# Value bias moved from TensorE's projection to GpSimd's attention work, and the router's slot and weight sums spread over the first twelve head projections

## The chip, the cores and the metric

The kernel runs on one core of a Trainium2 chip. The metric is the device time in microseconds of one execution. Engines are called PE (TensorE), DVE (VectorE), ACT (ScalarE), POOL (GpSimd) and SP (SyncE, which here only issues transfers).

## The reference

A layer of attention and a layer of routed experts read the same normalized rows, and the second one gates the first. T is 2048 rows, C is 512.

```python
xn = _layernorm(x, axis=-1)
q = (xn @ Wq + bq).reshape(B, T, H, HD)      # 16 heads of 128
k = (xn @ Wk + bk).reshape(B, T, HKV, HD)    # 4 heads
v = (xn @ Wv + bv).reshape(B, T, HKV, HD)    # 4 heads
q, k = _rope(q, cos, sin), _rope(k, cos, sin)
wei = softmax(where(mask, q @ k^T * scale, -inf))
s = (wei @ v) @ Wo + bo
scores = sqrt(softplus(xn @ gate_w.T))       # 32 experts
_, topk_idx = top_k(scores + bias, 6)
topk_w = scores[topk_idx] / sum * 1.5
# each row goes to slot (position among its expert's rows) of 6 experts, capacity 192
routed = sum over 6 of w_slot * expert(row)
g = _silu(routed + shared)
return x + s * g
```

## The kernel before

Every fp32 product is made of three matmuls on rounded parts: a value is split into a high part and the low rest, and `three_passes` (lines 77 to 79) multiplies high by high, high by low and low by high.

**Stage one** is `project`. Each engine has its own program; they meet only at semaphores. On PE the order is fixed by the list `FRONT` and the code behind it: for each group of four row tiles the transposes (line 549), one tile of values (three of them early, `EARLY_V`) and the router's logits; then the logits are turned back, and the other 13 value tiles follow, tiles 3 to 15. Between tile 13 and tile 14 PE runs `positions`, two matmuls that need `sel_ready` from DVE. A value tile is 12 matmuls and then one matmul of two rows (line 576) that adds the value bias, held as a rounded part and a rest in `bv_parts`. POOL makes these parts at the start from a copy of the bias that ACT's queue loads. In the same time DVE computes the router: top 6 of 32, six one-hot masks `hot(k)` of 128x512, the running counts (line 475 is the last), then for each of the six choices its weight (lines 478 and 479) and its slot (lines 486 and 487), and the integer slots `scat` (line 488). With `scat`, POOL issues 96 indirect transfers that scatter row numbers into the table `slot_token`; behind them in POOL's order stand the splits of the shared expert's weights (lines 253 and 257, eight operations of 128x512, then 260 and 263 of 128x1024).

**The projections** of the 20 rotated heads (16 of queries, 4 of keys) follow on PE: 48 matmuls of 512 columns each, in four units u = 0 to 3 with a PSUM bank each. A head n may start when its weights are split, `w_ready`. For each unit ACT copies the halves swapped with the bias (lines 323 and 324) into one of two buffers, DVE multiplies (lines 500 and 502) and adds (`rotate`, line 492, one unit late), and SP stores the unit. After the fourth store of head n, SP loads the weights of head n + 2 into the same buffer (line 206). ACT rounds them behind its swap of unit 1 of head n + 1 (`weight_hi`, line 297), and only then swaps unit 2; DVE takes the rest in the same place (`weight_lo`, line 373).

```python
sp.dma_start(w_raw[:, b:b + 1, :], ins["wqk"][bass.ds(2 * i + b + 2, 1)]...)   # behind store(n)
if u == 1 and count is not None:
    weight_hi(1 - b, count)                                                    # ACT
if u == 1 and more:
    weight_lo(1 - b, n + 2)                                                    # DVE
```

Then the shared expert, **attention** (`attend`: 4 key heads j, 16 strips each; POOL splits queries, keys and values with lines 837 and 840, the values of row group r in `values(r)`), the experts and the mix.

Of the kernel before, what the change touches and what calls it, by code (L numbers as in the profile page):

```python
# [19 lines left out]
F32 = mybir.dt.float32  # L20
# [61 lines left out]
def project(nc, ins, d, keep, block):  # L82

    with ExitStack() as ctx:
# [11 lines left out]
        bv, top_row, bv_parts = t2[0:2, 0, :], t2[0:2, 1, :], sb("bv_parts", [2, C], F32R)  # L96
        one_r = sb("one_r", [2, P], F32R)
        gw = t2[:, 2, 0:NC * E].rearrange("p (c e) -> p c e", e=E)
# [33 lines left out]
        x_half_loaded, gw_loaded, bias_chain = sem("x_half_loaded"), sem("gw_loaded"), sem("bias_chain")  # L132
        gw_ready, one_ready, bias_loaded = sem("gw_ready"), sem("one_ready"), sem("bias_loaded")
# [3 lines left out]
        chain, parts_ready = sem("chain"), sem("parts_ready")  # L137
# [30 lines left out]
        @block.sync  # L168
        def _(sp):

            sp.dma_start(xn[:, 0:2, :], xv[:, 0:2, :]).then_inc(x_half_loaded, 16)
            sp.dma_start(xn[:, 2:4, :], xv[:, 2:4, :]).then_inc(x_loaded[0], 16)
            sp.dma_start(cst[:, :], ins["cst"]).then_inc(const_loaded, 16)
            sp.dma_start(wv[:, :, :], ins["wv"]).then_inc(wv_loaded, 16)
            for q in range(1, NG):
                sp.dma_start(xn[:, 4 * q:4 * q + 4, :], xv[:, 4 * q:4 * q + 4, :]).then_inc(x_loaded[q], 16)
            sp.dma_start(rope[:, :, :], ins["rope"]).then_inc(rope_loaded, 16)
            for b in range(2):
                sp.dma_start(w_raw[:, b, :], ins["wqk"][b]).then_inc(w_loaded[b], 16)
# [12 lines left out]
            sp.dma_start(sgu, ins["sgu"]).then_inc(shared_loaded, 16)  # L192
            sp.dma_start(sdn, ins["sdn"]).then_inc(shared_loaded, 16)
            for u in range(NG):
                sp.sem_inc(rot_stored[u], 16)

            def store(n):
                for u in range(NG):
                    sp.wait_ge(rot_ready, 4 * n + u + 1)
                    sp.dma_start(d["qk"][bass.ds(n, 1), :, u * TG:(u + 1) * TG], t1[:, u:u + 1, :])\  # L200
                      .then_inc(rot_stored[u], 16)
            with sp.Fori(0, PAIRS - 1) as i:
                for b in range(2):
                    store(2 * i + b)

                    sp.dma_start(w_raw[:, b:b + 1, :], ins["wqk"][bass.ds(2 * i + b + 2, 1)].rearrange("a p c -> p a c"))\
                      .then_inc(w_loaded[b], 16)
            store(ROPED - 2)
            store(ROPED - 1)
            for u in range(NG):  # L210
                sp.wait_ge(rot_stored[u], 16 * (ROPED + 1))

        @block.gpsimd
        def _(pool):
# [3 lines left out]
            pool.wait_ge(small_loaded, 32)  # L218
            first, second, unit = (cst[0:2, C_ID + k:C_ID + k + 1].to_broadcast([2, C]) for k in (0, 1, C_ONES - C_ID))
            bias_steps = [0]  # L220

            def bias_link(out, left, right, op):

                bias_steps[0] += 1
                nc.gpsimd.tensor_tensor(out, left, right, op).then_inc(bias_chain, 1)
                pool.wait_ge(bias_chain, bias_steps[0])

            def bias_rows(raw, top_row, parts):

                bias_link(parts[:, :], raw[:, :], unit, ALU.mult)  # L230
                bias_link(raw[:, :], raw[:, :], parts[:, :].bitcast(F32), ALU.subtract)
                bias_link(raw[:, :], raw[:, :], second, ALU.mult)
                bias_link(top_row[:, :], parts[:, :].bitcast(F32), first, ALU.mult)
                nc.gpsimd.tensor_tensor(parts[:, :], top_row[:, :], raw[:, :], ALU.add).then_inc(parts_ready, 1)

            bias_rows(bv, top_row, bv_parts)
# [29 lines left out]
        def _(act):  # L266
            act.dma_start(gw[:, :, :], ins["gate_w"]).then_inc(gw_loaded, 16)
            act.dma_start(bv[:, :], ins["bv"].rearrange("a c -> (a c)").partition_broadcast(2)).then_inc(small_loaded, 16)
            act.dma_start(keep["bias_row"][:, :], ins["bo"].rearrange("a c -> (a c)").partition_broadcast(P)).then_inc(bias_loaded, 16)
# [86 lines left out]
        def _(dve):  # L356
# [32 lines left out]
            for q in range(NG):  # L389
# [26 lines left out]
                if q == 0:  # L416
# [4 lines left out]
                    dve.wait_ge(const_loaded, 16)  # L421
                    v.tensor_copy(one_r[:, :], cst[0:2, C_ONES:C_ONES + P]).then_inc(one_ready, 1)
                    dve.wait_ge(x_loaded[1], 16)
                    last = statistics(range(4, 8))
                if q < NG - 1:
                    link(last)
            v.tensor_copy(ones_b[:, :], cst[:, C_ONES:C_ONES + P])
# [25 lines left out]
            dve.wait_ge(small_loaded, 32)  # L453
# [23 lines left out]
            for k in range(K):  # L477
# [3 lines left out]
            dve.wait_ge(pos_ready, 1)  # L481
            link(v.tensor_scalar(rb, p_pos, float(CAP), FAR, ALU.is_ge, ALU.mult))
            link(v.tensor_tensor(rb, p_pos, rb, ALU.add))
            link(v.tensor_tensor(rb, rb, cst[:, C_BASE:C_BASE + E].unsqueeze(1).to_broadcast([P, NT, E]), ALU.add))
# [10 lines left out]
            def head(n, b, scale, more):  # L495
                for u in range(NG):
# [45 lines left out]
        def _(pe):  # L542
# [20 lines left out]
            def values(t):  # L563
# [7 lines left out]
                for c in range(NC):  # L571
                    three_passes(nc, out, xt_hi[:, c, a], xt_lo[:, c, a], wv_hi[:, c, :], wv_lo[:, c, :], c == 0, False)
                if t == 0:
                    pe.wait_ge(parts_ready, 1)
                    pe.wait_ge(one_ready, 1)
                nc.tensor.matmul(out, one_r[:, :], bv_parts[:, :], start=False, stop=True).then_inc(v_psum, 1)
# [66 lines left out]
            "shared_ready": shared_ready, "down_psum": down_psum, "down_evicted": down_evicted, "bias_loaded": bias_loaded}  # L643
# [15 lines left out]
def attend(nc, ins, d, keep, block, early, parts, mlp):  # L659
# [36 lines left out]
    split_hi = sem("split_hi")  # L696
# [137 lines left out]
    def _(pool):  # L834
# [26 lines left out]
        with pool.Fori(0, KV) as j:  # L861
# [19 lines left out]
            def values(r):  # L881
                pool.wait_ge(v_loaded[r], 16 * j + 16)

# [686 lines left out]
def build(nc, ins, out):  # L1570
# [10 lines left out]
    with ExitStack() as ctx:  # L1581
# [4 lines left out]
        keep["bias_row"] = sb("bias_row", [P, C])  # L1586
# [64 lines left out]
```

## Time and profile before

| | |
|---|---|
| runs | 1874.85, 1878.03, 1876.29 us; median 1876.29 |
| profiled execution | 1880.14 us, span 1877.9 us |
| granted TensorE clock | 0.996 of full speed on average |
| PE busy | 1829.2 us, 97% of the span |
| DVE, ACT, POOL busy | 1468.5, 1156.8, 720.2 us |

The span lies 2.2 us below the execution's own time, and that execution was 3.9 us longer than the median. Busy times overlap across engines; a matmul's record runs into the next one, so PE's pace is read from the starts of its rows and not from their durations. In a row of the timeline the columns are start (us from the span's start), duration (us), engine, line, operation, output, input and shapes, and in brackets the idle time of that engine ahead of it with what ended it. A number behind an x is how many such instructions one row merges.

### The profile page before, as it was taken

To read this page: it belongs to the slowest core of one execution; us is meant where nothing else is said; L and a number is where in the kernel's file an instruction comes from. 1 tells how busy PE (TensorE), PEld (TensorE's weight loads), DVE (VectorE), ACT (ScalarE), POOL (GpSimd) and SP (SyncE) were. 2 spreads that over 40 slices of the span, in tenths; PEclk is the share of its full clock that TensorE was granted. 3 is DMA by queue.
4 is the path that set the end of the run, shared out by engine and by line. 5 is a ranking of instruction groups with operands and counts; after the bars stand their busy time and mean duration, and the time that the engine had idled before them with its cause. 6 is when DMAs were issued, how large, how long until landed. Compare 5 with 4: busy or idle time off the path is not lost.

```text
span 1877.9 us, 31076 instructions
## 1 busy us (share of the span) xinstructions
PE 1829.2 (97%) x10033; PEld 1538.5 (82%) x10034; DVE 1468.5 (78%) x2793; ACT 1156.8 (62%) x2477; POOL 720.2 (38%) x548
## 2 busy tenths in 40 slices
PE   5999999999999999999999999999998999999998
PEld 3688888878888888888888888888887888888886
DVE  7887788478888888888878887888886666767887
ACT  2345555177777777777777777777775777772221
POOL 1057722432210621212522106212126666666886
PEclk9999999999999999999999999999999999999999
DMA  6243333321223122133112221221325998987852
GB/s 249 96 130 121 120 123 107 123 75 33 68 63 81 38 61 59 35 74 74 51 34 68 63 70 50 57 62 35 102 59 182 308 310 303 311 273 271 305 182 83
DMA packets 139252, 230.42 MB, mean 123 GB/s; under 512 B 29951, under 2 KB 71039, under 8 KB 132612
## 3 DMA queue, kind: packets, MB, share of 16 engines
q1 hardware_dynamic: 113504, 170.91, 29.1%
q10 hardware_dynamic: 10788, 32.87, 5.3%
q0 software_dynamic: 14848, 25.26, 4.5%
q8 instruction: 57, 0.93, 0.2%
q14 instruction: 55, 0.45, 0.1%
HBM read 174.23 MB, written 67.31 MB: 129 GB/s over the span
## 4 chain that ended last, share of the span: by engine, by line
PE 82%; issue 5%; POOL 5%; DMA 3%; ACT 2%; DVE 2%; POOLq 0%; ACTq 0%; SPq 0%; DVEq 0%
PE banks L77 14%; PE banks L79 14%; PE banks L78 14%; PE banks L1072 12%; PE banks L1049 7%; PE banks L1051 7%; PE banks L1050 6%; POOL chosen L1481 5%; PE banks L1360 4%; PE banks L1362 2%; DMA dn_raw<-in_wdn 1%; DMA rows_raw<-xn_rows,index 1%; PE banks L1139 1%; ACT prob L933 0%; DMA rows_raw<-in_wv 0%
## 5 line engine op out<-in xcount | busy, mean ns | idle before, releaser
L947 ACT ACTIVATE pt_hi<-banks 128x512 fp32r<-128x512 f32 (+3 forms) x640 | 343.1, 536 | 259.9 <-PE banks L1072 258.0
L1007 DVE TENSOR_TENSOR pt_lo<-banks,pt_hi 128x512 fp32r<-128x512 f32 (+3 forms) x640 | 389.0, 608 | 97.5 <-ACT pt_hi L947 89.0
L933 ACT ACTIVATE prob<-banks,row_min 128x512 f32<-128x512 f32 (+3 forms) x640 | 398.7, 623 | 16.2 <-DVE row_min L1000 12.9
L1072 PE MATMUL banks<-cst,prob 128*128 128x128 f32 x2176 | 342.7, 273 | 1.2 <-DVE pt_lo L1007 1.1
L1072 PEld LDWEIGHTS banks<-cst,prob 128*128 128x128 f32 x2176 | 269.2, 140 | 61.3 <-DVE pt_lo L1007 6.9
L837 POOL TENSOR_TENSOR left<-pair_raw,cst 128x512 fp32r<-128x512 f32 x64 | 83.6, 1306 | 586.0 <-PE banks L1051 387.9
L77 PE MATMUL banks<-pt_hi,bands 128*128 128x512 f32 (+3 forms) x640 | 284.8, 445 | 0.5
L983 DVE TENSOR_REDUCE chunk_min<-banks 128x1 f32<-128x512 f32 (+1 forms) x384 | 250.6, 653 | 33.8 <-PE banks L1051 23.2
L1049 PE MATMUL banks<-right,left 128*128 128x512 f32 (+3 forms) x640 | 238.3, 372 | 7.8 <-ACT prob L933 7.5
L79 PE MATMUL banks<-pt_hi,bands 128*128 128x512 f32 (+3 forms) x640 | 233.8, 365 | 0.0
L78 PE MATMUL banks<-pt_lo,bands 128*128 128x512 f32 (+3 forms) x640 | 233.6, 365 | 0.0
L1051 PE MATMUL banks<-right,bands 128*128 128x512 f32 (+3 forms) x640 | 232.6, 363 | 0.0
L1050 PE MATMUL banks<-bands,left 128*128 128x512 f32 (+3 forms) x640 | 230.4, 360 | 0.0
L1049 PEld LDWEIGHTS banks<-right,left 128*128 128x128 f32 x640 | 120.1, 188 | 39.2 <-ACT prob L933 14.2
L242 POOL DMA_INDIRECT slot_token<-tok,scat x96 | 101.2, 1055 | 118.8 <-DVE scat L488 89.8
L1481 POOL DMA_INDIRECT chosen<-expert_rows,slot_now x96 | 132.5, 1380 | 26.8 <-issue 24.9
L79 PEld LDWEIGHTS banks<-pt_hi,bands 128*128 128x128 f32 x640 | 120.4, 188 | 19.9
L1051 PEld LDWEIGHTS banks<-right,bands 128*128 128x128 f32 x640 | 120.2, 188 | 18.0
L1050 PEld LDWEIGHTS banks<-bands,left 128*128 128x128 f32 x640 | 120.6, 188 | 17.3
L933 ACT ACTIVATION_READ_ACCUMULATOR prob<-banks,row_min 128x1 f32 x640 | 131.2, 205 | 0.0
L1362 PE MATMUL banks<-et,bands 128*128 128x192 f32 x512 | 128.7, 251 | 0.0
L77 PEld LDWEIGHTS banks<-pt_hi,bands 128*128 128x128 f32 x640 | 121.3, 189 | 8.9 <-ACT head_out L956 3.3
(214 smaller groups left out, 3866.0 us busy)
## 6 DMA issues: line engine op xcount, KB each, us to landing
pair_raw<-in_wgu SPq DMA_DIRECT2D x32, 1024.0 KB, 7.6
qk_heads<-t SPq DMA_DIRECT2D x80, 256.0 KB, 2.5
pair_raw<-qk_heads SPq DMA_DIRECT2D x80, 256.0 KB, 5.0
inv_cols<-inverse_sums SPq DMA_DIRECT2D x64, 256.0 KB, 4.1
o_heads<-head_out SPq DMA_DIRECT2D x64, 256.0 KB, 3.0
pair_raw<-o_heads SPq DMA_DIRECT2D x16, 1024.0 KB
dn_raw<-in_wdn ACTq DMA_DIRECT2D x30, 512.0 KB, 5.6
expert_rows<-rows_out ACTq DMA_DIRECT2D x32, 384.0 KB, 4.0
```

The lines of the kernel that those rows point to most:

```text
L77: nc.tensor.matmul(out, a_hi, b_hi, start=first, stop=False)
L78: nc.tensor.matmul(out, a_hi, b_lo, start=False, stop=False)
L79: return nc.tensor.matmul(out, a_lo, b_hi, start=False, stop=last)
L933: nc.scalar.activation(prob[:, at:at + w], p_s[:, m % SRING, 0:w], ACT.Exp, bias=row_min[:, row % NRING:row % NRING + 1], scale=-1.0, accu ...
L947: nc.scalar.activation(pt_hi[:, m % PRING, x:TG], p_t[:, m % TRING, x:TG], ACT.Copy)\
L983: v.tensor_reduce(part, s, AX.X, ALU.min).then_inc(min_chain, 1)
L1007: v.tensor_tensor(pt_lo[:, m % PRING, x:TG], p_t[:, m % TRING, x:TG], pt_hi[:, m % PRING, x:TG].bitcast(F32), ALU.subtract).then_inc(pt_re ...
L1049: nc.tensor.matmul(out, q_hi[:, a], k_hi[:, keys], start=True, stop=False)
L1050: nc.tensor.matmul(out, q_hi[:, a], k_lo[:, keys], start=False, stop=False)
L1051: nc.tensor.matmul(out, q_lo[:, a], k_hi[:, keys], start=False, stop=True).then_inc(scores_ready, 1)
L1072: last = nc.tensor.transpose(p_t[:, m % TRING, i * P:(i + 1) * P], prob[:, at:at + P], ident)
L1481: pool.indirect_dma_start(chosen[:, b, k, :], None, d["expert"], bass.IndirectOffsetOnAxis(ap=slot[:, b, k:k + 1], axis=0), bounds_check=E ...
```

## The change

Three edits are made.

1. The matmul of line 576 goes, with the POOL operations that made `bv_parts` and the DVE cast of `one_r`. The bias is loaded to all 128 partitions as `value_bias`, and in attention POOL adds it to the loaded values ahead of their split, 16 times (4 row groups, 4 key heads). POOL's loop over j becomes straight code.
2. The bias transfers move from ACT's queue to SP's, behind the first two weight loads. The value bias is now 256 KB instead of 4 KB.
3. DVE no longer computes the six weights and six slots ahead of the projections. The slot of choice n is computed in head n (0 to 5), and the weight of choice n - 6 in head n (6 to 11), both behind unit 2's `rotate`. `slot_bases` (three operations) stands in head 0 behind unit 0. The integer slots, and with them POOL's scatter, follow head 5. DVE's heads 0 to 11 become straight code.

```diff
-            bias_rows(bv, top_row, bv_parts)
@@ sync
             for b in range(2):
                 sp.dma_start(w_raw[:, b, :], ins["wqk"][b]).then_inc(w_loaded[b], 16)
+            sp.dma_start(keep["value_bias"][:, :], ins["bv"].rearrange("a c -> (a c)").partition_broadcast(P)).then_inc(value_bias_loaded, 16)
+            sp.dma_start(keep["bias_row"][:, :], ins["bo"].rearrange("a c -> (a c)").partition_broadcast(P)).then_inc(bias_loaded, 16)
@@ vector
-            for k in range(K):
+            def weight_of(k):
                 link(v.tensor_tensor(rc, hot(k), score, ALU.mult))
                 link(v.tensor_reduce(wk[:, k, :], rc, AX.X, ALU.add))
...
-            for k in range(K):
+            def slot_of(k):
                 link(v.tensor_tensor(rc, hot(k), rb, ALU.mult))
                 link(v.tensor_reduce(dk[:, k, :], rc, AX.X, ALU.add))
-            v.tensor_copy(scat[:, :, :], dk[:, :, :]).then_inc(route_ready, 1)
...
                     if u == 1 and more:
                         weight_lo(1 - b, n + 2)
+                    if slot == 0 and u == 0:
+                        slot_bases()
+                    if slot is not None and u == 2:
+                        slot_of(slot)
+                    if share is not None and u == 2:
+                        weight_of(share)
                 rotate(n, NG - 1, scale)
             dve.wait_ge(rope_loaded, 16)
-            with dve.Fori(0, HEADS // 2) as i:
+            for n in range(K):
+                head(n, n % 2, QSCALE, True, slot=n)
+            v.tensor_copy(scat[:, :, :], dk[:, :, :]).then_inc(route_ready, 1)
+            for n in range(K, 2 * K):
+                head(n, n % 2, QSCALE, True, share=n - K)
+            with dve.Fori(K, HEADS // 2) as i:
@@ tensor
-                nc.tensor.matmul(out, one_r[:, :], bv_parts[:, :], start=False, stop=True).then_inc(v_psum, 1)
@@ gpsimd, attention
             def values(r):
                 pool.wait_ge(v_loaded[r], 16 * j + 16)
+                raw = v_raw[:, 4 * r:4 * r + 4, :]
+                bias = keep["value_bias"][:, j * HD:(j + 1) * HD].unsqueeze(1).to_broadcast([P, 4, HD])
+                nc.gpsimd.tensor_tensor(raw, raw, bias, ALU.add).then_inc(biased, 1)
+                pool.wait_ge(biased, NG * j + r + 1)
```

On DVE in the kernel before, head 0 begins behind the last slot and the integer slots (`xn` holds the router's masks and sums, `dk` the slots, `t` the rotated units):

```order
111 L486 TENSOR_TENSOR xn<-xn 128x512
112 L487 TENSOR_REDUCE dk<-xn 128x16
113 L488 CAST scat<-dk 128x96
114 L510 UNCONDITIONAL_BRANCH
115 L510 ISA
116 L499 ISA
117 L500 SCALAR_TENSOR_TENSOR t<-banks,swapped_and_raw,pair_raw 128x512
118 L502 SCALAR_TENSOR_TENSOR t<-swapped_and_raw,pair_raw 128x512
```

In the changed kernel, this is DVE in head 1, from the split of head 2's weights (`w_lo`) to unit 3 and the two last `rotate`:

```order
107 L352 TENSOR_TENSOR w_lo<-swapped_and_raw,w_hi 128x512
108 L479 SCALAR_TENSOR_TENSOR t<-banks,swapped_and_raw,pair_raw 128x512
109 L481 SCALAR_TENSOR_TENSOR t<-swapped_and_raw,pair_raw 128x512
110 L471 SCALAR_TENSOR_TENSOR t<-t 128x512
111 L466 TENSOR_TENSOR xn<-xn 128x512
112 L467 TENSOR_REDUCE dk<-xn 128x16
113 L479 SCALAR_TENSOR_TENSOR t<-banks,swapped_and_raw,pair_raw 128x512
114 L481 SCALAR_TENSOR_TENSOR t<-swapped_and_raw,pair_raw 128x512
115 L471 SCALAR_TENSOR_TENSOR t<-t 128x512 x2
```

The two rows on `xn` and `dk` are new here: they stand behind the split of the next weights and ahead of unit 3, whose `rotate` releases the load of the weights after those.

On PE before, the end of the first value tile and the start of the router's logits:

```order
11 L77 MATMUL banks<-wv_hi,xt_hi 128x512
12 L78 MATMUL banks<-wv_lo,xt_hi 128x512
13 L79 MATMUL banks<-wv_hi,xt_lo 128x512
14 L576 MATMUL banks<-bv_parts,one_r 128x512
15 L77 MATMUL banks<-xt_hi,gw_hi 32x512
```

and in the changed kernel:

```order
11 L77 MATMUL banks<-wv_hi,xt_hi 128x512
12 L78 MATMUL banks<-wv_lo,xt_hi 128x512
13 L79 MATMUL banks<-wv_hi,xt_lo 128x512
14 L77 MATMUL banks<-xt_hi,gw_hi 32x512
15 L78 MATMUL banks<-xt_lo,gw_hi 32x512
```

The bias matmul is gone from this and the 15 other value tiles; no other matmul moved.

## Rows read from the trace of the kernel before

**Rows 1.** Windows: busy us and instructions of PE, PEld, DVE, ACT, POOL.

```profile
57.00:101.00 44.00, 43.84 (x171) 30.64 (x171) 40.80 (x108) 12.02 (x19) 0.00 (x0) 1.00 0.19 73
101.00:319.00 218.00, 217.84 (x960) 179.88 (x960) 173.13 (x265) 121.00 (x179) 111.71 (x105) 1.00 0.38 123
```

**Rows 2.** Timeline of PE at the end of one value tile.

```profile
59.30 0.39 PE L79 MATMUL banks<-wv_hi,xt_lo 128*128 128x512 f32 x1
59.62 0.50 PE L576 MATMUL banks<-bv_parts,one_r 2*128 2x512 f32 x1
60.05 0.50 PE L77 MATMUL banks<-wv_hi,xt_hi 128*128 128x512 f32 x1
60.39 0.39 PE L78 MATMUL banks<-wv_lo,xt_hi 128*128 128x512 f32 x1
60.61 0.39 PE L79 MATMUL banks<-wv_hi,xt_lo 128*128 128x512 f32 x1
```

**Rows 3.** Timeline of PE: positions, and the first matmul of head 0.

```profile
94.01 0.38 PE L591 MATMUL banks<-before_b,ones_b 128*128 128x512 bf16 x1 [0.16 <-issue]
...
100.89 0.50 PE L77 MATMUL banks<-xt_hi,w_hi 128*128 128x512 f32 x1
```

**Rows 4.** Timeline of DVE: last running count; one slot.

```profile
87.23 0.17 DVE L475 TENSOR_TENSOR before_b<-before_b,sel_b 128x32 bf16<-128x32 bf16 x1
...
98.17 0.69 DVE L486 TENSOR_TENSOR xn<-xn 128x512 f32<-128x512 f32 x1
98.90 0.69 DVE L487 TENSOR_REDUCE dk<-xn 128x16 f32<-128x512 f32 x1
```

**Rows 5.** Timeline of DVE: the two value weight splits at the start.

```profile
14.80 1.22 DVE L382 TENSOR_TENSOR wv_lo<-rows_raw,wv_hi 128x1024 fp32r<-128x1024 f32 x1
...
17.65 1.68 DVE L382 TENSOR_TENSOR wv_lo<-rows_raw,wv_hi 128x1024 fp32r<-128x1024 f32 x1
```

**Rows 6.** Timeline of ACT: two roundings of weights, one head apart.

```profile
153.86 0.63 ACT L297 ACTIVATE w_hi<-swapped_and_raw 128x512 fp32r<-128x512 f32 x1 [2.21 <-DMA swapped_and_raw<-in_wqk]
164.65 0.63 ACT L297 ACTIVATE w_hi<-swapped_and_raw 128x512 fp32r<-128x512 f32 x1 [2.06 <-DMA swapped_and_raw<-in_wqk]
```

**Rows 7.** Timeline of DVE between those two.

```profile
154.53 0.69 DVE L373 TENSOR_TENSOR w_lo<-swapped_and_raw,w_hi 128x512 fp32r<-128x512 f32 x1 [0.89 <-ACT w_hi L297]
155.94 0.75 DVE L500 SCALAR_TENSOR_TENSOR t<-banks,swapped_and_raw,pair_raw 128x512 f32<-128x512 f32 x1 [0.71 <-ACT swapped_and_raw L324]
...
157.80 0.74 DVE L500 SCALAR_TENSOR_TENSOR t<-banks,swapped_and_raw,pair_raw 128x512 f32<-128x512 f32 x1
...
159.06 1.29 DVE L492 SCALAR_TENSOR_TENSOR t<-t 128x512 f32<-128x512 f32 x2
```

**Rows 8.** Timeline of SP's queue: two loads of head weights.

```profile
161.05 0.35 SPq L206 DMA_DIRECT2D swapped_and_raw<-in_wqk  x1
...
247.46 0.35 SPq L206 DMA_DIRECT2D swapped_and_raw<-in_wqk  x1
```

**Rows 9.** Timeline of ACT: the rounding that used the second load.

```profile
250.38 0.63 ACT L297 ACTIVATE w_hi<-swapped_and_raw 128x512 fp32r<-128x512 f32 x1 [0.76 <-DMA swapped_and_raw<-in_wqk]
```

**Rows 10.** Timeline of POOL: first and last of the 96 scatters; last split.

```profile
108.05 1.55 POOL L242 DMA_INDIRECT slot_token<-tok,scat  x1 [89.80 <-DVE scat L488]
...
237.11 1.14 POOL L242 DMA_INDIRECT slot_token<-tok,scat  x1 [0.30 <-issue]
...
321.95 2.73 POOL L263 TENSOR_TENSOR w_lo<-xn,w_hi 128x1024 fp32r<-128x1024 f32 x1
```

**Rows 11.** Timeline of DVE beside that split.

```profile
321.04 1.38 DVE L502 SCALAR_TENSOR_TENSOR t<-swapped_and_raw,pair_raw 128x512 f32<-128x512 f32 x1
322.34 3.48 DVE L492 SCALAR_TENSOR_TENSOR t<-t 128x512 f32<-128x512 f32 x2
```

**Rows 12.** Timeline of POOL: the first value split of key head 1.

```profile
643.76 1.30 POOL L837 TENSOR_TENSOR bands<-rows_raw,cst 128x512 fp32r<-128x512 f32 x1
```

**Rows 13.** Waits of the whole attention stage: PE's longest sort.

```profile
PE banks L1049 <- ACT prob L933: 7.5, 15, 1.1
```

More of the change, by code:

```diff
@@ L131, in project @@
         x_loaded = [sem(f"x_loaded{q}") for q in range(NG)]
-        x_half_loaded, gw_loaded, bias_chain = sem("x_half_loaded"), sem("gw_loaded"), sem("bias_chain")
-        gw_ready, one_ready, bias_loaded = sem("gw_ready"), sem("one_ready"), sem("bias_loaded")
+        x_half_loaded, gw_loaded = sem("x_half_loaded"), sem("gw_loaded")
+        gw_ready, bias_loaded, value_bias_loaded = sem("gw_ready"), sem("bias_loaded"), sem("value_bias_loaded")
         const_loaded, small_loaded, wv_loaded, rope_loaded, tok_loaded = (
@@ L136, in project @@
         var_ready, sd_ready, xn_ready, xn_stored = (sem(n) for n in ("var_ready", "sd_ready", "xn_ready", "xn_stored"))
-        chain, parts_ready = sem("chain"), sem("parts_ready")
+        chain = sem("chain")
         wv_hi_ready, wv_ready = sem("wv_hi_ready"), sem("wv_ready")
@@ L217, in _ @@
             pool.wait_ge(const_loaded, 16)
[L218 to L234, printed above, removed]
-            bias_rows(bv, top_row, bv_parts)
             pool.wait_ge(tok_loaded, 16)
@@ L426, in _ @@
                     link(last)
+            dve.wait_ge(const_loaded, 16)
             v.tensor_copy(ones_b[:, :], cst[:, C_ONES:C_ONES + P])
@@ L452, in _ @@
             score = ra
-            dve.wait_ge(small_loaded, 32)
+            dve.wait_ge(small_loaded, 16)
             link(v.tensor_tensor(rb, score, ebias[:, :].unsqueeze(1).to_broadcast([P, NT, E]), ALU.add))
@@ L475, in _, with slot_bases @@
             v.tensor_tensor(before_b[:, NT - 1, :], before_b[:, NT - 2, :], sel_b[:, NT - 2, :], ALU.add).then_inc(sel_ready, 1)
-            for k in range(K):
+            def weight_of(k):
                 link(v.tensor_tensor(rc, hot(k), score, ALU.mult))
                 link(v.tensor_reduce(wk[:, k, :], rc, AX.X, ALU.add))
[L481 to L484, printed above, removed]
-            for k in range(K):
+            def slot_bases():
+                dve.wait_ge(pos_ready, 1)
+                link(v.tensor_scalar(rb, p_pos, float(CAP), FAR, ALU.is_ge, ALU.mult))
+                link(v.tensor_tensor(rb, p_pos, rb, ALU.add))
+                link(v.tensor_tensor(rb, rb, cst[:, C_BASE:C_BASE + E].unsqueeze(1).to_broadcast([P, NT, E]), ALU.add))
+            def slot_of(k):
                 link(v.tensor_tensor(rc, hot(k), rb, ALU.mult))
                 link(v.tensor_reduce(dk[:, k, :], rc, AX.X, ALU.add))
-            v.tensor_copy(scat[:, :, :], dk[:, :, :]).then_inc(route_ready, 1)
             def rotate(n, u, scale):
@@ L493, in rotate, with head @@
                                        ALU.mult, ALU.add).then_inc(rot_ready, 1)
-            def head(n, b, scale, more):
+            def head(n, b, scale, more, slot=None, share=None):
                 for u in range(NG):
@@ L571, in values @@
                 for c in range(NC):
[L572 to L575, printed above, removed]
-                nc.tensor.matmul(out, one_r[:, :], bv_parts[:, :], start=False, stop=True).then_inc(v_psum, 1)
+                    last = three_passes(nc, out, xt_hi[:, c, a], xt_lo[:, c, a], wv_hi[:, c, :], wv_lo[:, c, :], c == 0, c == NC - 1)
+                last.then_inc(v_psum, 1)
             do = {"transpose": transposes, "logits": logits, "values": values}
@@ L695, in attend @@
     v_loaded = [sem(f"v_loaded{r}") for r in range(NG)]
-    split_hi = sem("split_hi")
+    split_hi, biased = sem("split_hi"), sem("biased")
     q_split, k_split, v_split = sem("q_split"), sem("k_split"), sem("v_split")
@@ L860, in _ @@
         pool.wait_ge(early["shared_ready"], NC + 1)
-        with pool.Fori(0, KV) as j:
+        pool.wait_ge(early["value_bias_loaded"], 16)
+        for j in range(KV):
             at = [0]
```

12 lines of the change are left out of this document (3 added, 9 removed).

## The prediction

> **What bounds the kernel now.** I read the busy time by stage first. From 57 to 101 us and from 101 to 319 us PE has no idle time worth naming: 43.84 of 44.00 us and 217.84 of 218.00 us [rows 1]. So stage one is paced by PE, and each matmul that goes is worth its step, as long as nothing else is as long as PE's work. The second reading asks just that of the 20 heads. They run back to back from 100.89 us to the window's end, less some 0.5 us [rows 1, 3]: 217.5/20 = 10.88 us each on PE. ACT's rounding of the next weights waits for a transfer in every head: idle 2.21 and 2.06 us ahead of it, and the two roundings shown are 164.65 - 153.86 = 10.79 us apart [rows 6]. That is a second ring beside PE, and I follow it once round. ACT rounds the weights of head n + 1 at 153.86; only behind that it swaps unit 2, so DVE, idle for 0.71 us, multiplies unit 2 from 155.94 and goes on to unit 3 at 157.80 and the last two `rotate` at 159.06 without a pause [rows 7]. The last one is done at 160.35, SP issues the next load at 161.05 [rows 8], and ACT rounds at 164.65. So the ring is 7.2 us from rounding to issue plus 3.6 us from issue to the next rounding, 10.79 us in all, and PE's head is 10.88. Head n + 1 starts on PE when DVE's `w_lo` ends, at 154.53 + 0.69 = 155.22 here; PE's own pace gives 100.89 + 5 x 10.88 = 155.3 [rows 3, 7]. There are 0.1 us of slack.
>
> **The change part by part.**
>
> *The bias matmuls.* Around the one shown the starts go 59.30, 59.62, 60.05, 60.39, steps of 0.32, 0.43 and 0.34 us, where without the bias matmul there are two ordinary steps of 0.23 us (60.39 to 60.61 is 0.22): 1.09 - 0.46 = 0.63 us saved [rows 2]. Sixteen of them: 10.1 us. Not all of it arrives. `positions` needs DVE's last running count, done at 87.23 + 0.17 = 87.40 [rows 4]. DVE's router work moves only by what the three early tiles save ahead of it, 1.9 us, to 85.5. PE comes to `positions` 14 tiles earlier than before, 94.0 - 14 x 0.63 = 85.2 [rows 3]; with the hand-over and the slightly smaller saving in front of the logits I put the new wait at 0.8 us. Left: 9.3 us.
>
> *The start.* POOL's bias chain shared the time of the second value weight split, which took 1.68 us against 1.22 us of the first, same shape [rows 5]: 0.46 us, and PE's first value tile waits for it. The 256 KB of bias rows no longer compete with the first loads; no row shows that cost, and I bound it by nothing and by a second 0.46 us or a little more. I take 0.8 us for both, bounds 0.3 and 1.1. Gains together: 10.1 us.
>
> *The slots and weights in heads 0 to 11.* The pair costs 98.90 - 98.17 = 0.73 us twice, 1.45 us [rows 4]. DVE is busy for 173 of 218 us in this stage [rows 1], so by its share this is free, and ahead of head 0 some 19.6 us of DVE's work are gone (twelve pairs and three bases), which PE did not wait for anyway. But the pair stands between unit 2 and unit 3, just where DVE had no pause [rows 7], and so inside the ring: 10.79 + 1.45 = 12.24 us. Until head 5 is done there is no scatter beside it. The load then comes back sooner: 250.38 - 247.46 = 2.92 us against 3.60 us [rows 6, 8, 9]; I take 3.1, nearer to the load without a scatter beside it. Ring without scatter 11.74, with it 12.24, PE 10.88. Excess 0.86 us in five heads (3 to 7) and 1.36 us in six (8 to 13), since a pair in head n delays the weights of head n + 2: 4.3 + 8.2 = 12.5 us of PE waiting for `w_ready`. Heads 1 and 2 are paid from slack at the start, because DVE no longer comes late to head 0; `slot_bases` (2.2 us) lies behind unit 0 of head 0, where only head 1's long loaded weights are next, and I cost it at nothing. Were its cover gone it would be up to 2 us once.
> Bounds: if the load comes back 0.4 us sooner than I take it in all 11 heads the sum is 8 us; with 0.4 us later, 17.
>
> *The scatter, moved.* Before it ran from 108.05 to 238.25, 130.2 us [rows 10]. Now head 0 starts on PE at 100.9 - 10.1 = 90.8; head 5 ends on DVE 75.6 us later (six heads of PE, 65.3; four waits, 3.4; about 7 through ACT and the slowed DVE), and POOL starts 1 us behind: from about 167.5 to 297.7. The stage ends at 90.8 + 217.5 + 12.5 = 320.8. So the eight shared weight splits, which stood one or two to a head, now come back to back: six at once near 298 to 306, when heads 17 and 18 meet (the conditions on `rot_ready` of the first three blocks are long met), two more with the last heads. They are done before PE needs them. What they do to DVE is seen at the end of the stage: beside POOL's split from 321.95 to 324.68, DVE's operation with two SBUF inputs took 1.38 us where 0.68 is usual, and the next two took 3.48 us where 1.29 is usual [rows 7, 10, 11]. DVE waited for POOL's operation to end, got one of its own through, and waited again. Five such operations (`t2` and `rotate`) stand in the ring between rounding and issue. If each waits for one split of 1.3 us the ring is longer by 5 x 1.3 = 6.5 us, less where they only touch in part; I take 3.5 us on PE, bounds 0 and 5.
> The page "SBUF — State Buffer" of the Trainium skill, section "Who interferes with whom", says that a VectorE instruction with two SBUF inputs contends with a GpSimd instruction that reads SBUF, and that the one issued second blocks fully. By that rule this term is real; without it, it would be 0.
>
> *The bias in attention.* 16 more operations like the value splits, 1.30 us each [rows 12], 21 us of POOL. The work that hides them is PE's own scores and products: its waits in the whole stage show none for POOL's splits, and the longest sort is 7.5 us for ACT [rows 13]. Cost 0; were the cover gone, it would be 1.3 us at the start of each of the four key heads, 5 us. The two bias loads lie in SP's queue ahead of the stores of `xn`, which are hidden by the rest of the front. Cost 0.
>
> **Sum**, against the profiled 1880.1 us: - 10.1 + 12.5 + 3.5 = + 5.9, 1886.0. That execution was 3.9 us above the median of the runs, so the median becomes 1876.3 + 5.9 = 1882.2 us. Everything behind the stage moves rigidly.
>
> **The rivals.** A difference under 0.2% (3.8 us) can't be told from none here.
>
> *The pairs are hidden (faster).* If DVE had slack in every head, as its busy share of 173/218 suggests, and the load came back early enough, only the gains stay: 1876.3 - 10.1 = 1866.2, or 1870 with the contention. For it: the idle time of DVE. Against: none of that idle time is between `w_lo` and the last `rotate` except the 0.71 us for the swap. It decides when the ring with the pair is under 10.88, which needs the load back in 10.88 - 7.2 - 1.45 = 2.2 us; the two shown took 3.60 and 2.92. Chance 0.15.
>
> *Gains and waits cancel (same).* Waits of 8 to 9 us, with 0 to 2 us of contention: 1873 to 1880. For it: the bound of the load's latency, and the splits may fall into units 0 and 1, where DVE has time. Chance 0.27.
>
> *The ring and the splits (slower), my forecast*: + 3.8 to + 10, own range 1880 to 1887. Chance 0.53. *Attention waits for the values too (slower)*, 2 to 5 us more, 1884 to 1887: for it, that each value split now follows an addition on POOL in the same queue; against it, the waits named above. Chance 0.05.
>
> **How the numbers follow.** Likeliest 1882.2. From 1870 to 1889 the range takes in the cancelling case, my own and the wait in attention, and leaves out most of the hidden case. Faster by over 0.2%: 0.17. Same: 0.26. Slower: 0.57.
>
> **What the changed profile would show.** Head 0's first matmul near 91 us. PE waiting for `w_lo` at the starts of about 11 heads from head 3 on, 0.9 us each and then 1.4. ACT's roundings 11.7 to 12.3 us apart until head 13 and 10.8 to 10.9 after. Scatter from about 168 to 298, then a stretch with DVE operations of 1.2 to 2 us and one long wait of PE near 310. Attention as long as before. The forecast is wrong if the roundings stay 10.9 us apart, or if the roundings drift but PE starts its heads on time.

## The result and the profile after

The changed kernel takes 1890.58 us (median of 4 runs, 1888.49 to 1892.53) against 1876.95 us of the kernel before beside it. The ratio is 1.0062, with a 95% interval of 1.0046 to 1.0078: 0.6% slower, 11.6 us. On the median that the prediction started from this is 1876.3 x 1.0062 = 1887.9 us, against 1882.2 predicted and a range up to 1889. The sign and the mechanism were right, the size was 5.7 us short: the time lies inside the whole range and 0.9 us above the band of 1880 to 1887 that the forecast's own case had.

The profiled execution took 1892.53 us (span 1890.7), the longest of its four; the span is 12.8 us longer than before, of which the sections below place 10.4 us up to attention, none in attention, and 2.4 us behind it.

**The front.** PE at `positions` and at head 0, columns as in [rows 3]:

```profile
86.51 0.39 PE L577 MATMUL banks<-sel_b,upper_b 128*128 128x512 bf16 x1 [0.58 <-DVE before_b L453]
...
92.41 0.39 PE L77 MATMUL banks<-xt_hi,w_hi 128*128 128x512 f32 x1
```

Head 0 starts 8.5 us earlier (100.89 - 92.41), where 10.1 were predicted. `positions` waits for DVE, as said (0.58 us). DVE at the start, columns as in [rows 5]:

```profile
14.92 1.22 DVE L361 TENSOR_TENSOR wv_lo<-rows_raw,wv_hi 128x1024 fp32r<-128x1024 f32 x1
...
17.70 1.21 DVE L361 TENSOR_TENSOR wv_lo<-rows_raw,wv_hi 128x1024 fp32r<-128x1024 f32 x1
```

The second split takes 1.21 us instead of 1.68, as predicted, but it starts at 17.70 where it started at 17.65. The bias rows are out of the way of the first loads, and neither split came sooner for it. The longer split goes with POOL's bias chain: in the four profiles here that have the chain (the kernel before and three of the experiments) one of the two splits takes 1.68 to 2.09 us, in the seven without it both take 1.21 or 1.22.

**The 20 heads.** Windows of the stage, columns as in [rows 1]:

```profile
92.40:329.00 236.60, 222.06 (x961) 178.75 (x959) 186.74 (x282) 120.81 (x178) 113.42 (x104) 1.00 0.35 114
```

PE is idle for 14.5 us, where before it was idle for 0.2 [rows 1]. The waits of that stretch, by what ended them: us in total, times, longest.

```profile
ACT w_hi L276 <- DMA swapped_and_raw<-in_wqk: 52.7, 18, 4.1
PE banks L77 <- DVE w_lo L352: 14.3, 12, 2.4
```

Twelve heads have such a wait, all for the low part of their weights (`w_lo`), and ACT waits for the load of the weights in each of the 18 heads behind the first two, whose weights were loaded long ahead. One turn of the ring, from three engines (ACT, SP's queue, PE):

```profile
137.74 0.63 ACT L276 ACTIVATE w_hi<-swapped_and_raw 128x512 fp32r<-128x512 f32 x1 [3.32 <-DMA swapped_and_raw<-in_wqk]
150.03 0.63 ACT L276 ACTIVATE w_hi<-swapped_and_raw 128x512 fp32r<-128x512 f32 x1 [3.56 <-DMA swapped_and_raw<-in_wqk]
```

```profile
134.41 0.35 SPq L206 DMA_DIRECT2D swapped_and_raw<-in_wqk  x1
146.56 0.35 SPq L206 DMA_DIRECT2D swapped_and_raw<-in_wqk  x1
```

```profile
139.23 0.49 PE L77 MATMUL banks<-xt_hi,w_hi 128*128 128x512 f32 x1 [0.87 <-DVE w_lo L352]
151.52 0.49 PE L77 MATMUL banks<-xt_hi,w_hi 128*128 128x512 f32 x1 [1.11 <-DVE w_lo L352]
```

Rounding to issue is 146.56 - 137.74 = 8.82 us, issue to the next rounding 3.47 us, the ring 12.29 us, and PE's two heads start 12.29 us apart. DVE in that turn, to be laid beside [rows 7]:

```profile
138.41 0.69 DVE L352 TENSOR_TENSOR w_lo<-swapped_and_raw,w_hi 128x512 fp32r<-128x512 f32 x1 [1.57 <-ACT w_hi L276]
139.89 0.75 DVE L479 SCALAR_TENSOR_TENSOR t<-banks,swapped_and_raw,pair_raw 128x512 f32<-128x512 f32 x1 [0.79 <-ACT swapped_and_raw L303]
...
141.76 0.69 DVE L466 TENSOR_TENSOR xn<-xn 128x512 f32<-128x512 f32 x1
142.48 0.69 DVE L467 TENSOR_REDUCE dk<-xn 128x16 f32<-128x512 f32 x1
143.20 0.75 DVE L479 SCALAR_TENSOR_TENSOR t<-banks,swapped_and_raw,pair_raw 128x512 f32<-128x512 f32 x1
```

The pair takes 143.20 - 141.76 = 1.44 us with no pause on either side. (The `rotate` just ahead of it is unit 1's, not unit 2's: a unit's `rotate` comes one unit late.) DVE now idles ahead of `w_lo` for 1.57 us (0.89 before): time that it has, but in the one place where it can't be used for the pair. The last roundings of the slowed heads and the next two:

```profile
248.09 0.63 ACT L276 ACTIVATE w_hi<-swapped_and_raw 128x512 fp32r<-128x512 f32 x1 [4.06 <-DMA swapped_and_raw<-in_wqk]
259.10 0.63 ACT L276 ACTIVATE w_hi<-swapped_and_raw 128x512 fp32r<-128x512 f32 x1 [2.29 <-DMA swapped_and_raw<-in_wqk]
269.67 0.63 ACT L276 ACTIVATE w_hi<-swapped_and_raw 128x512 fp32r<-128x512 f32 x1 [1.87 <-DMA swapped_and_raw<-in_wqk]
```

With the last pair gone they are 11.0 and 10.6 us apart again.

**The scatter and what follows it.** POOL, columns as in [rows 10]:

```profile
171.09 1.30 POOL L223 DMA_INDIRECT slot_token<-tok,scat  x1 [170.19 <-DVE scat L497]
...
300.33 0.97 POOL L223 DMA_INDIRECT slot_token<-tok,scat  x1 [0.30 <-issue]
301.40 1.32 POOL L234 TENSOR_TENSOR wv_hi<-xn,cst 128x512 fp32r<-128x512 f32 x1
302.80 1.63 POOL L238 TENSOR_TENSOR wv_lo<-xn,wv_hi 128x512 fp32r<-128x512 f32 x1
304.39 1.72 POOL L234 TENSOR_TENSOR wv_hi<-xn,cst 128x512 fp32r<-128x512 f32 x1
```

DVE beside it:

```profile
300.55 0.75 DVE L479 SCALAR_TENSOR_TENSOR t<-banks,swapped_and_raw,pair_raw 128x512 f32<-128x512 f32 x1 [1.37 <-ACT swapped_and_raw L303]
301.21 2.07 DVE L481 SCALAR_TENSOR_TENSOR t<-swapped_and_raw,pair_raw 128x512 f32<-128x512 f32 x1
303.20 1.77 DVE L471 SCALAR_TENSOR_TENSOR t<-t 128x512 f32<-128x512 f32 x1
304.90 1.75 DVE L352 TENSOR_TENSOR w_lo<-swapped_and_raw,w_hi 128x512 fp32r<-128x512 f32 x1
```

And PE, which waits for that `w_lo`:

```profile
306.78 0.49 PE L77 MATMUL banks<-xt_hi,w_hi 128*128 128x512 f32 x1 [2.41 <-DVE w_lo L352]
```

Three DVE operations with both inputs in SBUF take 1.75 to 2.07 us instead of 0.68, one ahead of them with an input in PSUM takes its usual 0.75, and POOL's take 1.6 to 1.7 instead of 1.3. The two engines take turns, one operation each. "SBUF — State Buffer" of the Trainium skill, "Who interferes with whom", says that the one issued second blocks until the other is through. From 302.80 us on the trace agrees: each row that starts beside the other engine's ends 0.5 to 1.2 us behind that one's end. At the first meeting DVE's row starts 0.19 us ahead of POOL's and DVE is the one held, so starts as close as that don't tell which was issued first.

**Attention.** A window from ACT's first copy of its outputs (`head_out`) to the last, columns as in [rows 1]; the changed kernel first, then the kernel before:

```profile
415.90:1435.40 1019.50, 1011.35 (x5932) 860.05 (x5931) 839.66 (x1810) 742.17 (x1941) 265.23 (x204) 1.00 0.23 59
```

```profile
405.50:1425.10 1019.60, 1011.45 (x5932) 860.10 (x5931) 839.76 (x1810) 742.11 (x1941) 247.25 (x190) 1.00 0.23 59
```

POOL works 18 us more there, and the stage is as long to 0.1 us.

### The profile page after: what moved, and what is told of

It reads as the page before. It is cut to its first block, busy times and chain, and to the rows that moved or that the text cites. A ratio compares the mean times of both kernels' runs of the same rounds, so it can differ in the third digit from the quotient of the medians.

```text
span 1890.7 us, 30768 instructions
## 1 busy us (share of the span) xinstructions
PE 1825.5 (97%) x10018; PEld 1536.5 (81%) x10018; DVE 1468.3 (78%) x2792; ACT 1156.2 (61%) x2477; POOL 733.7 (39%) x559
## 4 chain that ended last, share of the span: by engine, by line
PE 76%; DVE 6%; POOL 5%; issue 5%; DMA 3%; ACT 3%; SPq 0%; POOLq 0%; ACTq 0%; DVEq 0%
PE banks L77 12%; PE banks L1064 12%; PE banks L79 12%; PE banks L78 12%; PE banks L1041 7%; PE banks L1043 6%; PE banks L1042 6%; POOL chosen L1473 5%; PE banks L1352 4%; PE banks L1354 2%; DMA swapped_and_raw<-in_wqk 1%; PE banks L1131 1%; DVE t L479 1%; DVE t L481 1%; DVE t L471 1%
## 5 line engine op out<-in xcount | busy, mean ns | idle before, releaser
L1041 PEld LDWEIGHTS banks<-right,left 128*128 128x128 f32 x640 | 120.1, 188 | 39.3 <-ACT prob L925 14.5
L77 PE MATMUL banks<-xt_hi,w_hi 128*128 128x512 f32 x320 | 126.3, 395 | 14.5 <-DVE w_lo L352 14.3
L79 PEld LDWEIGHTS banks<-pt_hi,bands 128*128 128x128 f32 x640 | 120.4, 188 | 19.9
L1043 PEld LDWEIGHTS banks<-right,bands 128*128 128x128 f32 x640 | 120.2, 188 | 17.9
```

What stands on the lines that cost most here:

```text
L77: nc.tensor.matmul(out, a_hi, b_hi, start=first, stop=False)
L79: return nc.tensor.matmul(out, a_lo, b_hi, start=False, stop=last)
L1041: nc.tensor.matmul(out, q_hi[:, a], k_hi[:, keys], start=True, stop=False)
L1043: nc.tensor.matmul(out, q_lo[:, a], k_hi[:, keys], start=False, stop=True).then_inc(scores_ready, 1)
```

## The experiments

Two theories stood first. **Place** (mine, the ring): a pair costs because it stands between `w_lo` and the fourth store, on the way from one rounding to the next load. **Amount**: the pairs cost because DVE has some 20 us more to do among the heads. A third, **contention**, is the end of the heads: POOL's splits back to back behind a later scatter.

### The bias edits alone

The weights and slots go back ahead of the heads; the bias stays in attention.

```diff
+            for k in range(K):
+                weight_of(k)
+            slot_bases()
+            for k in range(K):
+                slot_of(k)
+            v.tensor_copy(scat[:, :, :], dk[:, :, :]).then_inc(route_ready, 1)
             dve.wait_ge(rope_loaded, 16)
-            for n in range(K):
-                head(n, n % 2, QSCALE, True, slot=n)
-            v.tensor_copy(scat[:, :, :], dk[:, :, :]).then_inc(route_ready, 1)
-            for n in range(K, 2 * K):
-                head(n, n % 2, QSCALE, True, share=n - K)
-            with dve.Fori(K, HEADS // 2) as i:
+            with dve.Fori(0, HEADS // 2) as i:
```

> The changed kernel with its third edit undone: all twelve pairs of weights and slots stand ahead of head 0 on DVE again, the bias edits stay. Ring theory (waits come from the pairs between unit 2 and unit 3, and from the late scatter): no head waits for its weights in a chain of heads, ACT's roundings stay 10.9 us apart once DVE has caught up. But PE reaches head 0 some 8.5 us earlier than before while DVE's routing ends only 1.5 to 2 us earlier, so head 1 must wait once for banks, 3 to 6 us. Net 2 to 5 us faster than before, 1872 to 1875. Rival (the bias edits themselves cost time, in attention or in the experts' stage): the stages behind the projections are 2 us or more longer than before here too, and the time is 1876 or more.

Measured: 1.0009 [0.9994, 1.0025], no change. The chain of waits is gone, and one wait stands in its place, on PE at head 1:

```profile
109.84 0.79 PE L77 MATMUL banks<-xt_hi,w_hi 128*128 128x512 f32 x1 [6.72 <-DVE w_lo L352]
```

```profile
109.02 0.68 DVE L352 TENSOR_TENSOR w_lo<-swapped_and_raw,w_hi 128x512 fp32r<-128x512 f32 x1
```

DVE's router work runs to 105.76 in this kernel, behind it come two units of head 0 and only then `w_lo`, at 109.02. So head 0 starts at 92.07, 8.8 us earlier, and 8.4 us are lost again in the heads (226.4 us against 218.0, from the first matmul of head 0 to the end of the last of head 19). The expectation missed here: the wait was longer than its 3 to 6 us, and the gain of 2 to 5 us did not come. It is not the rival's cause either: attention, from ACT's first copy of its outputs to the last, takes 1019.9 us against 1019.5, and the experts' stage up to the clearing of `chosen` is 2.0 us shorter than before. It matters for the reading of the whole change: taking the bias matmuls out is worth nothing as long as DVE's router sums stand ahead of head 0. They have to leave, and the question is where to.

### The router edit alone

The kernel before with edit 3, bias matmuls kept.

> The kernel before with the third edit alone: bias matmuls and bias chain stay, the pairs go into heads 0 to 11. Ring theory: the waits of the changed kernel appear in full, 15 to 16 us of ring and about 3 us where scatter and shared splits meet the last heads, nothing is gained: 1877 + 19 = 1896, range 1893 to 1898. Rival (the waits need the earlier start of head 0 or the bias edits): clearly less, 1888 or below.

Measured: 1.0103 [1.0079, 1.0126], 19 us slower. PE waits 13.5 us for `w_lo` in 12 heads. Two of ACT's roundings, 12.0 us apart:

```profile
160.68 0.63 ACT L297 ACTIVATE w_hi<-swapped_and_raw 128x512 fp32r<-128x512 f32 x1 [3.27 <-DMA swapped_and_raw<-in_wqk]
172.64 0.63 ACT L297 ACTIVATE w_hi<-swapped_and_raw 128x512 fp32r<-128x512 f32 x1 [3.24 <-DMA swapped_and_raw<-in_wqk]
```

The heads take 236.9 us, as in the changed kernel (237.0). All the loss comes from this edit. Against it the bias edits, laid on top, are worth 1.03 - 0.62 = 0.41%, 7.7 us, with some 5 us to either side by the two intervals.

### The same pairs, two units earlier

```diff
-                    if slot is not None and u == 2:
+                    if slot is not None and u == 0:
                         slot_of(slot)
-                    if share is not None and u == 2:
+                    if share is not None and u == 0:
                         weight_of(share)
```

> The changed kernel with each pair behind the multiplication of unit 0 instead of behind unit 2's rotate, so ahead of the rounding and out of the stretch from rounding to the last rotate. DVE's work is the same. Ring theory: the 15 to 16 us of waits at heads 2 to 13 are gone but for 1 to 2 us at head 1 (bases, pair and unit 1 ahead of its weight split); the contention of scatter and splits, about 3 us, stays or shifts: 1889 - 14 = 1875, range 1871 to 1878. Rival (it is the amount of DVE's work in a head, not its place): 1886 to 1892 as in the changed kernel.

Measured: 0.9982 [0.9969, 0.9996]. The same work in the same heads, and 0.8 points of ratio less than the changed kernel's 1.0062: 0.008 x 1877 = 15 us, within 4 us by the two intervals. ACT's roundings are 10.5 to 11.2 us apart in heads 3 to 7, and up to 11.6 us once the scatter runs; two of them:

```profile
125.09 0.63 ACT L276 ACTIVATE w_hi<-swapped_and_raw 128x512 fp32r<-128x512 f32 x1 [1.70 <-DMA swapped_and_raw<-in_wqk]
135.68 0.63 ACT L276 ACTIVATE w_hi<-swapped_and_raw 128x512 fp32r<-128x512 f32 x1 [1.41 <-DMA swapped_and_raw<-in_wqk]
```

Place, not amount. What remains are waits of 3.4 us for `w_lo` in 5 heads, 1.5 of them at head 1 and 1.1 at head 19, and, behind the heads, 3.1 us at the shared expert's first matmul, where POOL splits.

### The load earlier, the pairs left where they are

Another way to break the ring: SP issues the next load behind the second store of a head and not behind the fourth. There it waits only for unit 3's multiplication, the last to read the head's bias column, which lies in the buffer that the load fills (`t2_done` starts at 4).

```diff
-            def store(n):
-                for u in range(NG):
+            def store(n, units=range(NG)):
+                for u in units:
...
-                    store(2 * i + b)
+                    n = 2 * i + b
+                    store(n, range(2))
+                    sp.wait_ge(t2_done, 4 * n + 8)
                     sp.dma_start(w_raw[:, b:b + 1, :], ins["wqk"]...)
+                    store(n, range(2, NG))
```

> The changed kernel with the pairs where they are, and SP issuing the next weights behind the multiplication of unit 3 and ahead of the stores of units 2 and 3. Ring theory: from rounding to issue it loses the two rotates and one or two issues, 1.3 to 2 us, and comes to 10.4 to 11.1 us against PE's 10.88, so at most 2 us of ring waits are left: 1874 to 1880. Rival (place and amount of DVE's work delay the banks or the swaps, not the weights): no change, 1886 to 1892.

Measured: 0.9963 [0.9948, 0.9978], faster than the kernel before: 1870 us where it takes 1877, below the 1874 to 1880 expected, since no wait of the ring is left. ACT's roundings with the pairs in their old place:

```profile
120.91 0.63 ACT L278 ACTIVATE w_hi<-swapped_and_raw 128x512 fp32r<-128x512 f32 x1
131.79 0.63 ACT L278 ACTIVATE w_hi<-swapped_and_raw 128x512 fp32r<-128x512 f32 x1
```

10.88 us apart, which is PE's own pace, and no wait for the load in brackets. SP's queue shows why:

```profile
128.55 0.35 SPq L207 DMA_DIRECT2D swapped_and_raw<-in_wqk  x1
```

From rounding to issue it is 7.64 us now and not 8.8, so the ring, with the same pairs in it, fits under PE's head. PE's one wait for `w_lo` in this kernel, 1.7 us, is at head 19, beside POOL's splits. This is the strongest evidence of all: not an instruction of the router moved, only the way of the load got shorter.

### The load earlier, in the kernel before

The same edit there.

> The kernel before with the early load alone. Its profile showed the ring at 10.8 us beside PE's 10.88 and no wait: the roundings no longer wait for the transfer, PE's heads stay 10.88 us, the time is within 0.2% of before. Rival (before was in part bound by the ring too): faster by 2 us or more.

Measured: 1.0002 [0.9987, 1.0016], heads 218.0 us, as before. So the ring was not PE's bound before the change, only some 0.1 us under it, and the early load is no gain by itself.

### The slots ahead of the heads, the weights in unit 0

With the six slots back ahead of head 0 (11 us of DVE) the scatter starts early again; the six weights stand in heads 0 to 5.

```diff
-                    if share is not None and u == 2:
+                    if share is not None and u == 0:
                         weight_of(share)
...
+            slot_bases()
+            for k in range(K):
+                slot_of(k)
+            v.tensor_copy(scat[:, :, :], dk[:, :, :]).then_inc(route_ready, 1)
             dve.wait_ge(rope_loaded, 16)
             for n in range(K):
-                head(n, n % 2, QSCALE, True, slot=n)
-            v.tensor_copy(scat[:, :, :], dk[:, :, :]).then_inc(route_ready, 1)
-            for n in range(K, 2 * K):
-                head(n, n % 2, QSCALE, True, share=n - K)
-            with dve.Fori(K, HEADS // 2) as i:
+                head(n, n % 2, QSCALE, True, share=n)
+            with dve.Fori(K // 2, HEADS // 2) as i:
```

> The changed kernel with the three bases and all six slots ahead of head 0, where DVE has nothing else until PE has made unit 0, and the six weights in heads 0 to 5 behind unit 0. The scatter then starts near 99 us, as early as before or earlier. Ring theory with the contention: DVE comes 1 to 2 us late to head 0, which the four banks cover; no waits in a chain of heads, no meeting of scatter and last heads: all of the 8.5 us of the bias edits stays, 1877 - 8.5 = 1868.5, range 1866 to 1871. Rival (the bias edits cost 2 us behind the projections): 1870 to 1873.

Measured: 0.9962 [0.9949, 0.9975]. The heads take 219.0 us, with 0.4 us of waits for `w_lo` and 0.3 at the shared expert. With the pairs in unit 0 and a late scatter they took 222.8 us. By PE's starts the 3.8 us between them are 1.4 us at head 1, 1.2 us in heads 9 to 13 and 1.35 us at head 19, beside the splits. The wait at the shared expert (3.1 us there, 0.3 here) lies behind the heads and comes on top. So the contention is 1.35 + 2.8 = 4.2 us of the 6.6 us by which the two profiles differ up to the shared expert; the ratios differ by 0.2 points, 3.8 us, and their intervals allow both.

### The scatter held back, in the kernel before

One wait on POOL, so that the scatter starts behind head 5 and nothing else changes.

```diff
             pool.wait_ge(route_ready, 1)
+            pool.wait_ge(rot_ready, 4 * K)
```

> The kernel before, with POOL's scatter held back until head 5 is stored; no work of DVE is moved. The scatter ends near 300 us, and the shared weight splits come back to back beside heads 17 and 18. Contention theory: DVE's operations with two SBUF inputs take 1.2 to 2 us there and PE waits once or twice, 2 to 4 us in all: 1879 to 1881. Rival (those waits in the changed kernel came from the ring alone): no change, 1876 to 1878.

Measured: 1.0026 [1.0012, 1.004], 5 us slower where 2 to 4 were expected. POOL and DVE behind the scatter:

```profile
307.65 1.63 POOL L258 TENSOR_TENSOR wv_lo<-xn,wv_hi 128x512 fp32r<-128x512 f32 x1
...
322.92 2.35 POOL L261 TENSOR_TENSOR w_hi<-xn,cst 128x1024 fp32r<-128x1024 f32 x1 [2.55 <-PE banks L79]
```

```profile
308.05 1.77 DVE L493 SCALAR_TENSOR_TENSOR t<-t 128x512 f32<-128x512 f32 x1
309.75 1.77 DVE L374 TENSOR_TENSOR w_lo<-swapped_and_raw,w_hi 128x512 fp32r<-128x512 f32 x1
...
323.36 2.45 DVE L503 SCALAR_TENSOR_TENSOR t<-swapped_and_raw,pair_raw 128x512 f32<-128x512 f32 x1
```

PE, at head 19 and at the shared expert:

```profile
311.65 0.49 PE L77 MATMUL banks<-xt_hi,w_hi 128*128 128x512 f32 x1 [0.97 <-DVE w_lo L374]
325.96 0.47 PE L77 MATMUL banks<-xt_hi,wv_hi 128*128 128x512 f32 x1 [3.12 <-DVE t L503]
```

The contention shows without any pair in the heads, and it costs in two places: 1.3 us at head 19 by PE's starts, and 2.8 us more than before at the shared expert. The second is a matter of who comes first: DVE's last unit is 0.44 us behind POOL's long split and waits it out. In the changed kernel DVE's operation started 0.6 us ahead of that split, and PE waited 0.3 us there:

```profile
328.77 0.68 DVE L481 SCALAR_TENSOR_TENSOR t<-swapped_and_raw,pair_raw 128x512 f32<-128x512 f32 x1
```

```profile
329.37 2.95 POOL L241 TENSOR_TENSOR w_hi<-xn,cst 128x1024 fp32r<-128x1024 f32 x1 [4.75 <-PE banks L79]
```

The same 3.1 us stand at that place in two more profiles, with DVE's operation 0.44 or 0.45 us behind the split in both: the pairs in unit 0 and the half dose below.

### Half a dose

The changed kernel with the six weights ahead of the heads and only the six slots in heads 0 to 5, in the old place.

```diff
+            for k in range(K):
+                weight_of(k)
...
-            for n in range(K, 2 * K):
-                head(n, n % 2, QSCALE, True, share=n - K)
-            with dve.Fori(K, HEADS // 2) as i:
+            with dve.Fori(K // 2, HEADS // 2) as i:
```

> The changed kernel with only half the dose in the ring: the six weights ahead of head 0, the six slots between unit 2 and unit 3 of heads 0 to 5 as in the change. Ring theory: roundings 12.1 us apart for heads 3 to 7 only, then back to PE's pace; ring waits of 6 to 7.5 us instead of 15.8, late scatter and its contention as in the change, 3 to 4 us. Against the changed kernel's 0.62% slower that is 9 us less: 1878 to 1881 where before is 1877, 0.0 to 0.2% slower. Rival (one early delay shifts everything, whatever the number of pairs): 0.5% slower or more.

Measured: 1.002 [1.0006, 1.0035]. The last roundings with a pair between them and the first without:

```profile
161.27 0.63 ACT L276 ACTIVATE w_hi<-swapped_and_raw 128x512 fp32r<-128x512 f32 x1 [3.24 <-DMA swapped_and_raw<-in_wqk]
173.41 0.63 ACT L276 ACTIVATE w_hi<-swapped_and_raw 128x512 fp32r<-128x512 f32 x1 [3.43 <-DMA swapped_and_raw<-in_wqk]
184.12 0.63 ACT L276 ACTIVATE w_hi<-swapped_and_raw 128x512 fp32r<-128x512 f32 x1 [1.98 <-DMA swapped_and_raw<-in_wqk]
```

12.1 us and then 10.7: each pair pays in its own turn, and the heads take 227.8 us, half way between 218.0 and 237.0. PE waits 7.2 us for `w_lo` in 7 heads, 2.3 of them at head 19 beside the splits, and 3.1 us at the shared expert.

### Slots ahead and load earlier together

> Both cures together: bias edits kept, slots ahead of head 0, weights of the router behind unit 0 of heads 0 to 5, and the next head's weights loaded ahead of the stores of units 2 and 3. Ring theory: with the slots ahead alone no head waited in a chain (0.4 us of waits for the weight split in all), so the early load has nothing left to give: the same as the slots ahead alone, 0.3 to 0.5% faster than before. Rival (the ring still costs hidden time there): 0.6% faster or more.

Measured: 0.9949 [0.993, 0.9968], 1871.13 us, the best median here and 0.5% under the kernel before. Its interval overlaps those of its two parts (0.9962 and 0.9963), so either part alone is about as good: each removes nearly all waits, and what both keep is the bias gain. The heads take 218.7 us.

## Why the prediction came out as it did

- **The bias matmuls** (gain 10.1, arriving 9.3): the saved steps were right, and so was the new wait at `positions` (0.8 predicted, 0.58 measured). DVE's last running count, which ends that wait, came at 86.45 and not at 85.5. **The start** (0.8) was wrong in its second half: the bias rows' transfer cost nothing, and the faster split (0.47 us) started 0.05 us later, so the start gave 0.4 us (PE's first value matmul at 19.06 instead of 19.48), the predicted lower bound being 0.3. Head 0 came 8.5 us sooner and not 10.1. In this profile 1.4 us of the difference lie in one stretch, told below, where PE ran at the lower granted clock; it shows up in some executions of either kernel's front. As an account of the difference it is only in part shown: the three profiles without bias matmuls and without the stretch reach head 0 just 0.1 to 0.7 us sooner than this one.
- **The ring** (12.5): right in mechanism, in the heads it names and in its end after head 13. Mis-sized, and the largest single error: 15.3 us over heads 3 to 13. Heads 1 and 2, put at nothing, cost another 0.7 us. Six roundings from 113.23 to 173.98, before the scatter, stand 60.75/5 = 12.15 us apart (11.74 predicted); from there to 248.09 it is 74.11/6 = 12.35 (12.24 predicted). Over a head of PE that is 5 x 1.27 + 6 x 1.47 = 15.2. Both parts were short: the load takes 3.2 to 3.5 us from issue to rounding without a scatter beside it (3.1 taken from a single row), and rounding to issue took 8.7 to 8.8 us, not 8.65, and 9.1 in the first of them. The bound of 17 held.
- **How waits add up.** The listed waits for `w_lo` are 14.3 us, the heads are 19 us longer. The starts around 139.23 show part of it: the last matmul ahead started at 137.97 and the next one behind at 139.56, so the two steps took 1.59 us where two usual ones take 0.46, 1.13 us lost for a listed wait of 0.87. Counted so, the twelve heads lose 17.9 us, and four more (1, 2, 14 and 19) lose 0.1 to 0.4 us each with next to nothing listed, 1.2 us together: 19.1 in all. The prediction counted from starts, so this did not bear on it.
- **Contention** (3.5, bounds 0 and 5): 3.1 us, 2.7 at head 18 and 0.4 at head 19; the held-back scatter put it at 0.26% [0.12, 0.40] in the kernel before, though there most of it fell behind the heads. Right in kind; that 3.5 came so near is in part luck, since it was a choice between wide bounds and depends on which of the two engines comes first. The scatter itself began at 171.1 us and not at 167.5. One thing was not seen: the long split at the end can catch DVE's last unit for 3.1 us. It did not here.
- **Router work that "PE did not wait for anyway"**: true of the kernel before, and false as soon as head 0 starts earlier. The bias edits alone gave nothing. The prediction's sum is right only since both edits come together.
- **Attention and the bias loads** (0): right, to 0.1 us over 1019.5 us.
- **Everything behind moves rigidly**: ACT's first copy of attention's outputs is 10.4 us late, the span's end 12.8. The rest lies in the experts' stage; there the time from the last such copy to DVE's clearing of `chosen` lies between 263.4 and 271.9 us in the eleven profiles, in no order that follows the edits (the kernel before 265.4, the changed one 267.6; 271.1 in the kernel before with the early load, 263.4 with the bias edits alone). I take it for scatter between executions, not for the change's; no run separates the two. By the profile up to attention the change costs 10.4 us; by the ratio of all runs 8.6 to 14.6.
- **The rivals.** Hidden pairs fell with the 12 waits. Cancelling fell with the size of the ring: 15.3 + 3.1 us of loss, and 0.7 at heads 1 and 2, against 8.5 of gain.

## What to carry to other kernels

Busy shares don't say where an engine has time: DVE was idle for a fifth of the stage, and 1.45 us put in one particular place of every head cost nearly all of itself, while the same 1.45 us two units earlier cost little. Before adding work to an engine, follow each ring that passes through it (buffer free, load, round, multiply, store) once round and compare its length with the pace of the engine that sets the time: a ring 0.1 us under that pace is a second bound. And when two edits come together, ask of each what it is worth without the other: here one freed time that only the other could let through.

## What the runs showed of the hardware

A stretch of the front at the lower granted clock, in the changed kernel's profile (windows, columns as in [rows 1]) and PE's rows in it:

```profile
45.00:50.00 5.00, 2.49 (x17) 1.61 (x16) 3.19 (x7) 2.63 (x5) 0.00 (x0) 0.93 0.76 283
50.00:55.00 5.00, 4.32 (x19) 1.81 (x17) 0.00 (x0) 1.04 (x2) 0.00 (x0) 0.72 0.23 89
```

```profile
49.47 0.64 PE L77 MATMUL banks<-xt_hi,gw_hi 128*32 128x512 f32 x1 [1.41 <-DVE xt_lo L387]
49.90 0.63 PE L78 MATMUL banks<-xt_lo,gw_hi 128*32 128x512 f32 x1
50.33 0.63 PE L79 MATMUL banks<-xt_hi,gw_lo 128*32 128x512 f32 x1
```

Steps of 0.43 us where 0.23 is usual: the 1.2 GHz level and not 2.4. PE had been busy for 2.49 of the 5 us ahead, in short pieces. Seven matmuls, 49.47 to 52.46, lose 7 x 0.2 = 1.4 us. The profile of before has none of it (granted clock 1.00 from 50 to 56 us), but the early-load version of that same kernel does (0.72), and so do the router edit alone (0.75), the held-back scatter (0.63) and the changed kernel with its pairs in unit 0 (0.72) or its slots ahead (0.76, with and without the early load). The bias edits alone, the changed kernel with the early load alone and the half dose don't (1.00 each). Compared among profiles without the stretch, head 0 starts at 100.89 with bias matmuls and at 91.74 to 92.29 without; among those with it, at 102.62 to 103.66 and 92.41 to 92.78. The gain of the bias edits at head 0 is then 8.6 to 9.2 us by the first comparison, which has a single profile with bias matmuls, and 9.8 to 11.3 by the second; the 9.3 + 0.4 that the corrected terms give lies between them.
